# Expert tables converted by DRAM-to-DRAM transfers from GpSimd in a fused RWKV and product-key-expert layer on 8 Trainium2 cores

## The chip, the cores and the metric

The kernel runs on all 8 cores of one Trainium2 chip. Each core works on its own batch element of 2048 tokens and holds its own copy of all weights; the cores do not exchange anything. Cores 0 to 3 are one die and cores 4 to 7 the other. The metric is the device time in microseconds of the slowest core. A core's TensorE is PE in the profile, VectorE is DVE, ScalarE is ACT, GpSimd is POOL and SyncE, which here only issues transfers, is SP. All transfers of a core run on its 16 DMA engines, whichever engine issued them.

## The reference

For one core x is 2048 tokens of 1024 features. What matters for this change is the expert part, which reads two tables of 16,384 rows of 1024 f32 (67 MB each):

```
xn = layernorm(x)
s  = Wo(sigmoid(Wr xr) * wkv(Wk xk, Wv xv))        # a recurrence along the tokens
q  = xn @ Wq.T                                     # 2 halves x 4 heads x 64
sx, ix = top_k(q[0] . keys, 8); sy, iy = top_k(q[1] . keys, 8)
scores, pk = top_k(sx + sy over 8 x 8 pairs, 8);  indices = (ix * 128 + iy)[pk]
down, up = down_embed[indices], up_embed[indices]  # 4 heads x 8 rows per token
w   = silu(sum_d xn * down) * softmax(scores)
mlp = silu(xn @ Wg.T) * (xn @ Wu.T) @ Wd.T         # 4096 wide
out = x + s * silu(mlp + sum_hk w * up)
```

## The kernel before

**Two halves.** The first half computes everything that doesn't need the tables' rows: layernorm and transposes of the 16 token tiles of 128, the k, v and r products, the recurrence, the keys' top 8 and the pairs' top 8 (which give `expi`, 32 row numbers for each token), and the gate and up products of the MLP. The hidden values and the recurrence's output are stored to DRAM (`h1_scr`, printed h_scr in the profile, and `rw_scr`). PE runs 32 units u of this (L575 to L591), each with four pairs of gate and up products. Meanwhile the two tables are converted to bf16 and written side by side into `tabb`, a DRAM tensor of 16,384 rows of 2048 bf16: a row's first 2048 B are the down row and the next 2048 B the up row.

**The second half** takes the 512 groups of (token tile, expert slot) in order. For each, GpSimd gathers 128 rows of `tabb`, one for each partition, 4096 B each, into one of 11 slots of SBUF (L478, 8 rows for each DMA engine). VectorE forms the dot product with the normed tokens (L954 for even groups, L961 for odd ones, whose sum ScalarE makes in L1179), ScalarE takes the silu (L1184), VectorE puts the weight on a diagonal (L915), and PE multiplies that with the up row (L643). The down product of the MLP (L619) and Wo (L636) are laid between the groups, from the stored hidden values and from Wd and Wo tiles that SP loads (L374, L383) and GpSimd casts (L458, L464).

**How the tables are converted.** There are NCH = 256 chunks n of 128 rows of 1024, even n from `downE` and odd n from `upE`. SP loads a chunk (512 KB, `load_tab`, L325) into one of 4 f32 ring buffers; GpSimd casts it into one of 4 bf16 buffers (L446); SP waits for the cast (L340), stores the 256 KB into `tabb` (L341) and loads the chunk four further on into the ring buffer that came free. The first four loads are issued among the token loads (L330 to L334). The ring buffers are also those of the first token tiles.

**What sets the order around it.** All queues are in program order. GpSimd first casts 28 weight tiles (L440), then the 256 chunks, then waits for all stores (L447 to L449), and only then begins with the gathers. Of these the first 6 need only their row numbers; from the 7th on the slots lie where weights of the first half were, so the wait is for the last k, v and r products (L472 to L475); from the 12th on each waits for PE to be done with the slot (L477). SP works off all conversion steps before it comes to the wait for the last k product (L344), the first two token loads of the second half (L336), a row of waits for the end of the first half (L348 to L362), and the Wd loads. ScalarE issues its own weight loads and the stores of hidden values.

Of the kernel before, what the change touches and what calls it, by code (L numbers as in the profile page):

```python
# [26 lines left out]
NU = NB * KC  # L27
RING = 4
NCH = 2 * NEXP // 128
NSLOT = 11  # L30
NG = 32
NW0 = 28
# [40 lines left out]
def ts(i, n=128):  # L73
    return slice(i * n, (i + 1) * n)


def build():
# [58 lines left out]
    def b16(off, n):  # L136
        return ar_b[:, off // 2:off // 2 + n]
# [4 lines left out]
    ring = [f32(A_RING + s * 4096, 1024) for s in range(RING)]  # L142
    xin = ring + [f32(A_MIX + 8192 + i * 4096, 1024) for i in range(4)]
    x_at = (0, 1, 2, 3, 4, 5, 6, 7, 0, 1, 2, 3, 6, 7, 0, 1)
    tout = [b16(A_TOUT + s * 2048, 1024) for s in range(RING)]
    wk_m = [b16(A_WK + m * 2048, 1024) for m in range(KC)]
    wv_m = [b16(A_WV + m * 2048, 1024) for m in range(KC)]
    wr_m = [b16(A_WR + m * 2048, 1024) for m in range(KC)]
# [61 lines left out]

    ld_vec, ld_keys = sem("ld_vec"), sem("ld_keys")
    ld_x = [sem("ld_x%d" % i) for i in range(8)]
    ld_ring = [sem("ld_ring%d" % i) for i in range(RING)]
    st_tab = [sem("st_tab%d" % i) for i in range(RING)]
    ld_pre = [sem("ld_pre%d" % i) for i in range(8)]
    ld_gu = [sem("ld_gu%d" % i) for i in range(2)]
    st_h1 = [sem("st_h1_%d" % i) for i in range(4)]
# [6 lines left out]
    ld_xt = [sem("ld_xt%d" % i) for i in range(4)]  # L224
    st_out = [sem("st_out%d" % i) for i in range(4)]

    pool_iota, pool_pre, pool_cast, pool_d = (sem("pool_" + n) for n in ("iota", "pre", "cast", "d"))

    pe_tr, pe_k, pe_v, pe_r, pe_q, pe_sim, pe_g, pe_u, pe_up, pe_h1, pe_wd, pe_wo = (
        sem("pe_" + n) for n in ("tr", "k", "v", "r", "q", "sim", "g", "u", "up", "h1", "wd", "wo"))  # L230
# [88 lines left out]
    def sync_prog(e):  # L319
        def load_x(t):  # L320
            e.dma_start(out=xin[x_at[t]], in_=d_x[ts(t), :]).then_inc(ld_x[x_at[t]], 16)

        def load_tab(n):
            s = (n + 2) % RING
            e.dma_start(out=ring[s], in_=(d_down, d_up)[n % 2][ts(n // 2), :]).then_inc(ld_ring[s], 16)  # L325

        for t in range(8):
            load_x(t)

        for t, load, n in ((0, load_x, 8), (1, load_x, 9), (2, load_x, 10), (3, load_x, 11), (6, load_x, 12),  # L330
                           (7, load_x, 13), (8, load_x, 14), (9, load_x, 15), (10, load_tab, 0), (11, load_tab, 1),
                           (14, load_tab, 2), (15, load_tab, 3)):
            e.wait_ge(dv_xnt, t + 1)
            load(n)  # L334
        def load_xt(t):
            e.dma_start(out=xt[t % 4], in_=d_x[ts(t), :]).then_inc(ld_xt[t % 4], 16)  # L336

        for n in range(NCH):
            s = n % RING
            e.wait_ge(pool_cast, n + 1)  # L340
            e.dma_start(out=d_tabb[ts(n // 2), ts(n % 2, 1024)], in_=tout[s]).then_inc(st_tab[s], 16)  # L341
            if n + RING < NCH:
                load_tab(n + RING)
        e.wait_ge(pe_k, NU)  # L344
        load_xt(0)
        load_xt(1)
# [83 lines left out]
    def gpsimd_prog(e):  # L430
        e.iota(out=c_identf, pattern=[[1, 128]], base=0, channel_multiplier=-1,
               allow_small_or_imprecise_dtypes=True).then_inc(pool_iota, 1)
        e.iota(out=c_iota[:], pattern=[[1, 8]], base=0, channel_multiplier=0,
               allow_small_or_imprecise_dtypes=True).then_inc(pool_iota, 1)
        for half in (0, 64):
            e.dma_start(out=keys_t[half:half + 64, :], in_=d_keys).then_inc(ld_keys, 16)
        for c in range(NW0):
            d, w, m = pre_order[c]
            e.wait_ge(ld_pre[c % 8], 16 * (c // 8 + 1))
            e.tensor_copy(out=w[m], in_=pre_st[c % 8]).then_inc(pool_pre, 1)  # L440
        for n in range(NCH):
            s = n % RING
            e.wait_ge(ld_ring[(n + 2) % RING], 16 * (n // RING + 1))
            if n >= RING:
                e.wait_ge(st_tab[s], 16 * (n // RING))
            e.tensor_copy(out=tout[s], in_=ring[(n + 2) % RING]).then_inc(pool_cast, 1)  # L446
        for s in range(RING):  # L447
            e.wait_ge(st_tab[s], 16 * (NCH // RING))
        e.wait_ge(pool_cast, NCH)  # L449

        def cast_d(c):
            if c < NIC:
                e.wait_ge(ld_d[c % 4], 16 * (c // 4 + 1))
                if c == 0:
                    e.wait_ge(pe_q, 4 * NB)
                    e.wait_ge(pe_u, 4 * NIC)
                    e.wait_ge(ac_gu, 2 * NIC)
                e.tensor_copy(out=wd_ic[c], in_=wd_st[c % 4]).then_inc(pool_d, 1)  # L458
            else:
                c -= NIC  # L460
                e.wait_ge(ld_o[wo_at[c]], 16 * (wo_at[:c].count(wo_at[c]) + 1))
                if c in (0, 6):
                    e.wait_ge(pool_d, NIC + c)
                e.tensor_copy(out=wo_c[c], in_=wo_st[wo_at[c]]).then_inc(pool_d, 1)  # L464

        cast_after = {18 + 3 * c // 2: c for c in range(NDW - 1)}
        cast_after[86] = NDW - 1
        for t in range(NT):
            e.wait_ge(dv_idx, t + 1)
            for j in range(32):  # L470
                n = t * 32 + j
                if n == 6:  # L472
                    e.wait_ge(pe_k, NU)
                    e.wait_ge(pe_v, NU)
                    e.wait_ge(pe_r, NU)  # L475
                if n >= NSLOT:
                    e.wait_ge(pe_up, n - NSLOT + 1)  # L477
                e.indirect_dma_start(  # L478
                    out=gslot[n % NSLOT], out_offset=None, in_=d_tabb,
                    in_offset=IndirectOffsetOnAxis(ap=expi[:, n:n + 1], axis=0)).then_inc(gath[n % NSLOT], 16)  # L480
                if n in cast_after:
                    cast_d(cast_after[n])
# [776 lines left out]
```

## Time and profile before

Three runs took 1882.11, 1885.3 and 1886.22 us (median 1885.3). The profiled execution has a span of 1921.3 us on its slowest core, core 1; the durations below are that execution's.

| | us or share |
|---|---|
| median of the runs | 1885.3 |
| span of the profiled execution, slowest core | 1921.3 |
| PE busy | 1338.9 (70%) |
| DVE busy | 1347.2 (70%) |
| ACT busy | 861.6 (45%) |
| POOL busy | 952.2 (50%) |
| share of the software queue q0 (issued by POOL) in the 16 DMA engines' span | 43.8% |
| share of q1 (issued by SP) | 43.2% |
| share of q10 (issued by ACT) | 11.5% |

Busy shares are averages over both halves. The slices show where each engine works; the DMA row gives the mean busy share of the 16 DMA engines in tenths. A queue's share is the time that its packets took, over the span of 16 engines; a packet of this kernel is one table row or one tile row, and each transfer has 16 small ones beside it that count its completion.

### The profile page before, as it was taken

The page shows a single profiled execution, that of the slowest core. Times are in us where ns is not written, and L with a number is a line of the kernel's source. Part 1 is how long each engine was busy: PE and PEld are TensorE (multiplying, and loading weights), DVE is VectorE, ACT ScalarE, POOL GpSimd, SP SyncE. Part 2 cuts the span into 40 slices and gives each one's busy share as a digit, 9 for nine tenths or more (in the row PEclk, how much of TensorE's full clock was granted, in tenths as well). Part 3 has the DMA queues.
Part 4 walks back from the last instruction along what each step waited for, and adds up shares of the span by engine and source line. Part 5 has one row for each costly group of instructions (what it writes and reads, how often), then busy time and mean ns, then how long its engine had stood idle before and what let it go on. Part 6 is the DMA issues. An engine that isn't in the chain of part 4 may idle for free.

```text
span 1921.3 us, 24716 instructions; the slowest of 8 cores (1876.5 to 1921.3 us)
## 1 busy us (share of the span) xinstructions
PE 1338.9 (70%) x5504; PEld 513.7 (27%) x5504; DVE 1347.2 (70%) x2827; ACT 861.6 (45%) x1666; POOL 952.2 (50%) x844
## 2 busy tenths in 40 slices
PE   1288978987899879981333666768566876667666
PEld 1133423433344334430000122223122322222222
DVE  5758787888778887881654766767566766667777
ACT  2545564555455554540322343434344444444444
POOL 2533343333333333344657765646556556655663
PEclk9889999999899989996555678879988998998898
DMA  9999999999999999999999999999999999999998
GB/s 291 308 312 315 309 311 319 306 303 302 291 314 304 307 303 308 304 305 281 321 328 322 305 328 316 318 307 318 313 318 323 311 315 325 319 316 314 325 321 284
DMA packets 202000, 597.54 MB, mean 311 GB/s; under 512 B 20864, under 2 KB 41344, under 8 KB 201856
## 3 DMA queue, kind: packets, MB, share of 16 engines
q0 software_dynamic: 73888, 268.73, 43.8%
q1 hardware_dynamic: 93456, 263.23, 43.2%
q10 hardware_dynamic: 34512, 63.99, 11.5%
q8 instruction: 49, 0.80, 0.2%
q14 instruction: 95, 0.78, 0.1%
HBM read 504.91 MB, written 91.23 MB: 310 GB/s over the span
## 4 chain that ended last, share of the span: by engine, by line
DMA 70%; POOL 8%; issue 8%; PE 7%; DVE 4%; ACT 2%; SPq 1%; ACTq 0%; DVEq 0%; POOLq 0%
DMA arena<-downE 31%; DMA arena<-tabb,expi 27%; DMA arena<-upE 5%; POOL arena L446 4%; POOL arena L478 3%; DMA arena<-wkS 3%; DMA arena<-wdT 2%; PE ps_a L643 1%; ACT arena L1179 1%; DVE arena L954 1%; PE ps_b L619 1%; SPq L341 1%; DMA arena<-wrS 1%; DVE arena L961 1%; PE ps_a L619 1%
## 5 line engine op out<-in xcount | busy, mean ns | idle before, releaser
L478 POOL DMA_INDIRECT arena<-tabb,expi x512 | 578.9, 1131 | 363.6 <-PE ps_a L643 114.1
L446 POOL CAST arena<-arena 128x1024 bf16<-128x1024 f32 x256 | 293.8, 1149 | 517.9 <-DMA arena<-downE 268.9
L954 DVE SCALAR_TENSOR_TENSOR arena<-arena 128x1024 bf16<-128x1024 bf16 x256 | 322.7, 1260 | 186.0 <-DMA arena<-tabb,expi 161.6
L1179 ACT ACTIVATE arena<-arena 128x1024 bf16<-128x1024 bf16 x256 | 270.5, 1057 | 336.1 <-DVE arena L961 271.6
L498 PE MATMUL ps_b<-arena 128*128 128x512 bf16 x1024 | 250.9, 388 | 41.2 <-ACT arena L1090 41.2
L643 PE MATMUL ps_a<-arena 128*128 128x512 bf16 x384 | 137.8, 448 | 183.9 <-DVE arena L915 165.3
L961 DVE TENSOR_TENSOR arena<-arena 128x1024 bf16<-128x1024 bf16 x256 | 178.2, 696 | 112.8 <-DMA arena<-tabb,expi 95.2
L498 PE MATMUL ps_c<-arena 128*128 128x512 bf16 x1024 | 245.6, 383 | 14.7 <-DVE arena L857 14.6
L1184 ACT ACTIVATE wfin<-dots 128x1 f32<-128x1 f32 x512 | 100.5, 203 | 253.0 <-DVE arena L954 195.2
L643 PE MATMUL ps_d<-arena 128*128 128x512 bf16 x320 | 119.4, 464 | 128.4 <-DVE arena L915 107.9
L915 DVE TENSOR_SCALAR arena<-c_identb,wfin,probs 128x128 bf16<-128x128 bf16 x512 | 177.0, 346 | 30.5 <-ACT wfin L1184 22.3
L857 DVE TENSOR_TENSOR arena<-arena,ps_c 128x512 bf16<-128x512 bf16 x128 | 85.2, 680 | 122.0 <-PE ps_c L498 102.1
L643 PE MATMUL ps_b<-arena 128*128 128x512 bf16 x320 | 105.3, 413 | 87.6 <-DVE arena L915 72.7
L1090 ACT ACTIVATE arena<-ps_b 128x512 bf16<-128x512 f32 x128 | 73.4, 596 | 197.5 <-PE ps_b L498 189.5
L498 PE MATMUL ps_a<-arena 128*128 128x512 bf16 x512 | 129.9, 400 | 36.8 <-ACT arena L1059 21.6
L498 PEld LDWEIGHTS ps_b<-arena 128*128 128x128 bf16 x1024 | 97.9, 99 | 173.2 <-issue 63.3
L498 PEld LDWEIGHTS ps_c<-arena 128*128 128x128 bf16 x1024 | 99.4, 98 | 144.8 <-issue 29.6
L619 PE MATMUL ps_a<-arena 128*128 128x512 bf16 x384 | 117.0, 420 | 0.0
L643 PEld LDWEIGHTS ps_a<-arena 128*128 128x128 bf16 x384 | 29.2, 100 | 280.6 <-issue 272.8
L498 PE MATMUL ps_d<-arena 128*128 128x512 bf16 x384 | 94.3, 394 | 12.0 <-ACT arena L1139 12.0
L619 PE MATMUL ps_d<-arena 128*128 128x512 bf16 x320 | 99.1, 420 | 0.0
L619 PE MATMUL ps_b<-arena 128*128 128x512 bf16 x320 | 95.3, 409 | 0.0
(102 smaller groups left out, 1619.7 us busy)
## 6 DMA issues: line engine op xcount, KB each, us to landing
arena<-downE SPq DMA_DIRECT2D x128, 512.0 KB, 10.9
arena<-upE SPq DMA_DIRECT2D x128, 512.0 KB, 11.3
tabb<-arena SPq DMA_DIRECT2D x256, 256.0 KB, 9.4
arena<-x_nat SPq DMA_DIRECT2D x32, 512.0 KB, 14.5
arena<-wgS ACTq DMA_DIRECT2D x32, 512.0 KB, 9.4
arena<-wuS ACTq DMA_DIRECT2D x32, 512.0 KB, 9.4
arena<-wdT SPq DMA_DIRECT2D x32, 512.0 KB, 10.8
arena<-h_scr SPq DMA_DIRECT2D x32, 352.0 KB
```

The source lines that it names most:

```text
L446: e.tensor_copy(out=tout[s], in_=ring[(n + 2) % RING]).then_inc(pool_cast, 1)
L478: e.indirect_dma_start(out=gslot[n % NSLOT], out_offset=None, in_=d_tabb, in_offset=IndirectOffsetOnAxis(ap=expi[:, n:n + 1], axis=0)).the ...
L498: mm = e.matmul(out, w[:, ts(kc)], rhs(kc), start=(kc == 0), stop=(kc == KC - 1))
L619: mm = e.matmul(ps_e[t % 3][:, ts(n, 512)], lhsT, wd_ic[ic][:, ts(n, 512)], start=(ic == 0 and wd_tiles[w] == (w,)), stop=(ic == NIC - 1 a ...
L643: mm = e.matmul(ps_e[w % 3][:, ts(n, 512)], diag[g % 4], gslot[slot][:, 1024 + n * 512:1536 + n * 512], start=(g == 0 and wd_tiles.get(w) ...
L857: e.tensor_tensor(out=h1_part(n), in0=h1_part(n), in1=ps_u[n % 2].rearrange("p (t n) -> p t n", t=4), op=ALU.mult).then_inc(dv_h1, 1)
L915: e.tensor_scalar(out=diag[n % 4], in0=c_identb[:], scalar1=wfin[:, g:g + 1], scalar2=probs[:, n:n + 1], op0=ALU.mult, op1=ALU.mult).then_ ...
L954: e.scalar_tensor_tensor(out=gslot[slot][:, 0:1024], in0=gslot[slot][:, 0:1024], scalar=1.0, in1=xnl, op0=ALU.mult, op1=ALU.mult, accum_ou ...
L961: e.tensor_tensor(out=pdot[q % 2], in0=gslot[slot][:, 0:1024], in1=xnl, op=ALU.mult).then_inc(dv_prod, 1)
L1090: e.activation(out=h1_part(n), in_=ps_g[n % 2].rearrange("p (t n) -> p t n", t=4), func=AF.Silu).then_inc(ac_sg, 1)
L1179: e.activation(out=pdot[q % 2], in_=pdot[q % 2], func=AF.Copy, accum_out=dots[:, g:g + 1]).then_inc(ac_dots, 1)
L1184: e.activation(out=wfin[:, g:g + 1], in_=dots[:, g:g + 1], func=AF.Silu).then_inc(ac_silu, 1)
```

## The change

GpSimd issues one transfer from DRAM to DRAM for each chunk, from the f32 table straight into the bf16 half row of `tabb`, with the cast done on the way. SP's loads and stores of the tables, GpSimd's casts, and the bf16 buffers go. The 8 semaphores `st_tab` let 8 such transfers be under way: transfer n waits until transfer n - 8 has landed. GpSimd waits for all of them before the gathers, as it did for the stores.

```
+NCAST = 8
-    tout = [b16(A_TOUT + s * 2048, 1024) for s in range(RING)]
...
-        for t, load, n in ((0, load_x, 8), (1, load_x, 9), (2, load_x, 10), (3, load_x, 11), (6, load_x, 12),
-                           (7, load_x, 13), (8, load_x, 14), (9, load_x, 15), (10, load_tab, 0), (11, load_tab, 1),
-                           (14, load_tab, 2), (15, load_tab, 3)):
+        for t, n in ((0, 8), (1, 9), (2, 10), (3, 11), (6, 12), (7, 13), (8, 14), (9, 15)):
             e.wait_ge(dv_xnt, t + 1)
-            load(n)
+            load_x(n)
...
-        for n in range(NCH):
-            s = n % RING
-            e.wait_ge(pool_cast, n + 1)
-            e.dma_start(out=d_tabb[ts(n // 2), ts(n % 2, 1024)], in_=tout[s]).then_inc(st_tab[s], 16)
-            if n + RING < NCH:
-                load_tab(n + RING)
         e.wait_ge(pe_k, NU)
...
         for n in range(NCH):
-            s = n % RING
-            e.wait_ge(ld_ring[(n + 2) % RING], 16 * (n // RING + 1))
-            if n >= RING:
-                e.wait_ge(st_tab[s], 16 * (n // RING))
-            e.tensor_copy(out=tout[s], in_=ring[(n + 2) % RING]).then_inc(pool_cast, 1)
-        for s in range(RING):
-            e.wait_ge(st_tab[s], 16 * (NCH // RING))
-        e.wait_ge(pool_cast, NCH)
+            s = n % NCAST
+            if n >= NCAST:
+                e.wait_ge(st_tab[s], 16 * (n // NCAST))
+            e.dma_start(out=d_tabb[ts(n // 2), ts(n % 2, 1024)],
+                        in_=(d_down, d_up)[n % 2][ts(n // 2), :]).then_inc(st_tab[s], 16)
+        for s in range(NCAST):
+            e.wait_ge(st_tab[s], 16 * (NCH // NCAST))
```

GpSimd's program before, from the keys to the first Wd cast (arena is the one SBUF tensor that holds all tiles; xN is a repeat of the row):

```order
L436 DMA arena<-keysP 64x1024 x2
L440 CAST arena<-arena 128x1024 x28
L446 CAST arena<-arena 128x1024 x256
L478 DMA arena<-tabb,expi 128x2048 x19
L458 CAST arena<-arena 128x1024
```

GpSimd's program now, the same place, first where the transfers begin and then where they end:

```order
L424 DMA arena<-keysP 64x1024 x2
L428 CAST arena<-arena 128x1024 x28
L433 DMA tabb<-downE 128x1024
L433 DMA tabb<-upE 128x1024
L465 DMA arena<-tabb,expi 128x2048 x19
L445 CAST arena<-arena 128x1024
```

The 256 casts between weight casts and gathers have become 256 transfers (128 pairs of the two L433 rows); nothing else moved on GpSimd.

SP's program before, at the end of the conversion:

```order
L325 DMA arena<-upE 128x1024
L341 DMA tabb<-arena 128x1024 x4
L336 DMA arena<-x_nat 128x1024 x3
L374 DMA arena<-wdT 128x1024 x16
L336 DMA arena<-x_nat 128x1024
L366 DMA arena<-h_scr 128x1408 x3
```

SP's program now, from its first row of transfers:

```order
L320 DMA arena<-x_nat 128x1024 x16
L330 DMA arena<-x_nat 128x1024 x3
L362 DMA arena<-wdT 128x1024 x16
L330 DMA arena<-x_nat 128x1024
L354 DMA arena<-h_scr 128x1408 x3
```

The 16 token loads of the first half are now followed by the token and Wd loads of the second half; 256 loads and 256 stores between them are gone. The order of PE, DVE and ACT is the same as before.

## Rows read from the trace of the kernel before

**Rows 1.** The page's 40 slices, DMA engines' share and traffic, core 1:
```profile
DMA  9999999999999999999999999999999999999998
GB/s 291 308 312 315 309 311 319 306 303 302 291 314 304 307 303 308 304 305 281 321 328 322 305 328 316 318 307 318 313 318 323 311 315 325 319 316 314 325 321 284
```

**Rows 2.** The page's chain that ended last, shares of the span:
```profile
DMA arena<-downE 31%; DMA arena<-tabb,expi 27%; DMA arena<-upE 5%; POOL arena L446 4%; POOL arena L478 3%; DMA arena<-wkS 3%; DMA arena<-wdT 2%; PE ps_a L643 1%; ACT arena L1179 1%; DVE arena L954 1%; PE ps_b L619 1%; SPq L341 1%; DMA arena<-wrS 1%; DVE arena L961 1%; PE ps_a L619 1%
```

**Rows 3.** Windows: PE, PEld, DVE, ACT, POOL busy us (instructions), PE clock, DMA share, GB/s:
```profile
200.00:300.00 100.00, 82.41 (x366) 34.73 (x365) 85.08 (x186) 59.31 (x81) 38.20 (x31) 0.95 1.01 308
700.00:800.00 100.00, 89.10 (x420) 38.67 (x419) 74.37 (x174) 51.43 (x71) 36.33 (x33) 0.98 1.00 306
900.00:1000.00 100.00, 32.68 (x66) 4.52 (x66) 52.29 (x86) 27.36 (x68) 64.82 (x59) 0.50 0.99 318
```

**Rows 4.** Timeline, DVE's last of the first half (start us, us):
```profile
875.03 0.29 DVE L851 TENSOR_TENSOR probs<-probs,arena 128x128 f32<-128x128 f32 x1
```

**Rows 5.** Timeline, POOL and DVE where the second half begins ([idle before <- releaser]):
```profile
895.79 1.04 POOL L446 CAST arena<-arena 128x1024 bf16<-128x1024 f32 x1 [0.57 <-DMA arena<-upE]
901.26 1.02 POOL L478 DMA_INDIRECT arena<-tabb,expi  x1 [4.43 <-DMA tabb<-arena]
...
903.18 0.85 DVE L942 TENSOR_SCALAR arena<-arena,mv,rstd 128x1024 bf16<-128x1024 f32 x1 [27.86 <-DMA arena<-x_nat]
912.80 1.22 DVE L954 SCALAR_TENSOR_TENSOR arena<-arena 128x1024 bf16<-128x1024 bf16 x1 [8.76 <-DMA arena<-tabb,expi]
```

**Rows 6.** Lines L446 and L857 on core 3 (ns min/median/max, first and last start):
```profile
L446 POOL CAST arena<-arena x256: 1040/1041/2064, 84.8 to 871.1; 128x1024 bf16<-128x1024 f32 x128
...
L857 DVE TENSOR_TENSOR arena<-arena,ps_c x128: 664/680/690, 122.3 to 879.2; 128x512 bf16<-128x512 bf16 x128
```

**Rows 7.** POOL's groups: busy us, mean ns, idle before; last row: L446's starts:
```profile
L478 POOL DMA_INDIRECT arena<-tabb,expi x512 | 578.9, 1131 | 363.6 <-PE ps_a L643 114.1 <-issue 110.9 <-PE ps_b L643 69.6
L446 POOL CAST arena<-arena 128x1024 bf16<-128x1024 f32 x256 | 293.8, 1149 | 517.9 <-DMA arena<-downE 268.9 <-DMA arena<-upE 248.7
...
L446 POOL CAST arena<-arena x256: 1040/1041/1992, 85.1 to 895.8; 128x1024 bf16<-128x1024 f32 x128
```

**Rows 8.** Waits of SP's queue (us in total, times, longest):
```profile
SPq L340 <- POOL arena L446: 550.7, 253, 6.0
```

**Rows 9.** Timeline of SP's queue at the end of the conversion:
```profile
897.31 2.12 SPq L336 DMA_DIRECT2D arena<-x_nat  x3
899.48 2.43 SPq L374 DMA_DIRECT2D arena<-wdT  x4
```

**Rows 10.** DMA queues from 200 to 800 us (packets, MB, share of 16 engines):
```profile
DMA packets 78064, 183.44 MB, mean 306 GB/s; under 512 B 7181, under 2 KB 25081, under 8 KB 78012
...
q1 hardware_dynamic: 52585, 143.61, 77.2%
q10 hardware_dynamic: 25427, 39.23, 23.4%
```

**Rows 11.** DMA queues from 7 to 13 us, the keys' transfers:
```profile
q0 software_dynamic: 144, 0.26, 27.4%
```

**Rows 12.** DMA queues from 1300 to 1600 us, the gathers:
```profile
q0 software_dynamic: 22354, 81.40, 85.7%
```

**Rows 13.** Spans of cores 1 and 3:
```profile
core 1: 1921.3 us, clock 0.878
...
core 3: 1889.6 us, clock 0.880
```

**Rows 14.** DVE's groups from 100 to 850 us, and a wait of ACT:
```profile
L745 DVE TENSOR_TENSOR arena<-arena 128x512 f32<-128x512 f32 x31 | 33.1, 1066 | 3.2
...
L748 DVE TENSOR_TENSOR arena<-arena,ps_a 128x512 f32<-128x512 f32 x31 | 21.2, 684 | 0.5
...
ACT arena L1066 <- DVE arena L745: 29.4, 24, 2.4
```

More of the change, by code:

```diff
@@ L212, in build @@
     ld_x = [sem("ld_x%d" % i) for i in range(8)]
-    ld_ring = [sem("ld_ring%d" % i) for i in range(RING)]
-    st_tab = [sem("st_tab%d" % i) for i in range(RING)]
+    st_tab = [sem("st_tab%d" % i) for i in range(NCAST)]
     ld_pre = [sem("ld_pre%d" % i) for i in range(8)]
@@ L225, in build @@
     st_out = [sem("st_out%d" % i) for i in range(4)]
-    pool_iota, pool_pre, pool_cast, pool_d = (sem("pool_" + n) for n in ("iota", "pre", "cast", "d"))
+    pool_iota, pool_pre, pool_d = (sem("pool_" + n) for n in ("iota", "pre", "d"))
     pe_tr, pe_k, pe_v, pe_r, pe_q, pe_sim, pe_g, pe_u, pe_up, pe_h1, pe_wd, pe_wo = (
@@ L321, in load_x @@
             e.dma_start(out=xin[x_at[t]], in_=d_x[ts(t), :]).then_inc(ld_x[x_at[t]], 16)
-        def load_tab(n):
-            s = (n + 2) % RING
-            e.dma_start(out=ring[s], in_=(d_down, d_up)[n % 2][ts(n // 2), :]).then_inc(ld_ring[s], 16)
         for t in range(8):
             load_x(t)
-        for t, load, n in ((0, load_x, 8), (1, load_x, 9), (2, load_x, 10), (3, load_x, 11), (6, load_x, 12),
-                           (7, load_x, 13), (8, load_x, 14), (9, load_x, 15), (10, load_tab, 0), (11, load_tab, 1),
-                           (14, load_tab, 2), (15, load_tab, 3)):
+        for t, n in ((0, 8), (1, 9), (2, 10), (3, 11), (6, 12), (7, 13), (8, 14), (9, 15)):
             e.wait_ge(dv_xnt, t + 1)
-            load(n)
+            load_x(n)
         def load_xt(t):
             e.dma_start(out=xt[t % 4], in_=d_x[ts(t), :]).then_inc(ld_xt[t % 4], 16)
-        for n in range(NCH):
-            s = n % RING
-            e.wait_ge(pool_cast, n + 1)
-            e.dma_start(out=d_tabb[ts(n // 2), ts(n % 2, 1024)], in_=tout[s]).then_inc(st_tab[s], 16)
-            if n + RING < NCH:
-                load_tab(n + RING)
         e.wait_ge(pe_k, NU)
```

## The prediction

> **What bounds the kernel now.** I read the page from the top: the busy shares, then the 40 slices, then the chain. The reader is to see that no engine is full, and that the row of the 16 DMA engines stands at 9 in all but one slice, at 281 to 328 GB/s whatever PE does [rows 1]. The chain says the same: the table loads are 31 + 5% of it, the gathers 27% [rows 2]. So transfers bound both halves of the program.
>
> The windows come next. From 200 to 800 us the DMA share is 1.00 to 1.01 at 306 to 308 GB/s, with PE busy 82 to 89%. From 900 to 1000 us it is 0.99 at 318 GB/s, with PE busy only 33% and its clock granted at 0.50 (1.2 of 2.4 GHz) [rows 3]. In the first half there is thus a second limit just below the DMA one.
>
> Last, the seam between the halves, in order of time on core 1. VectorE, last to finish, is free at 875.3 us [rows 4]. GpSimd still casts until 896.8 us, waits 4.43 us for the last store, and issues the first gather at 901.26 us. VectorE sits idle for 27.86 and 8.76 us until tokens and first gather have landed, and starts its first dot product at 912.80 us [rows 5]. Conversion is the last of the first half by some 25 us on this core. On core 3 it isn't: last cast at 871.1 us, last dense product at 879.2 us [rows 6].
>
> **The change part by part.** *Removed on GpSimd:* 256 casts, 293.8 us busy [rows 7], which waited 268.9 + 248.7 us for the loads [rows 7]. GpSimd was not the bound, so the casts themselves give nothing directly. *Added there:* 256 issues. The nearest row is the indirect issue of 128 rows, 1.13 us [rows 7]; 256 x 1.13 = 290 us, against 812 us from 85.1 to 896.8, or 3.17 us a transfer. That is hidden by the transfers themselves. If the issue took over 3.17 us it would be the bound.
>
> *Removed on SP:* 256 loads, 256 stores and the 550.7 us of waiting for casts [rows 8]. SP then stands at the wait for the last k matmuls, ahead of the token loads. In before these and the first Wd loads go out at 897.3 and 899.5 us [rows 9]; now they go when the dense part ends, at about 876 us on core 1, even if conversion still runs. The four table loads issued ahead of the first cast go as well. The first transfer leaves at 85 us, when the first cast started; the queues are full until then, so I cost this at nothing (3 us at most, one transfer).
>
> *The main term* is what one table row costs a DMA engine. From 200 to 800 us the SP queue holds 77.2% of 16 engines: 0.772 x 600 x 16 = 7411 us for 143.61 MB, that is 23,374 rows loaded (4096 B) and stored (2048 B), so **317 ns a row** with its share of completion packets [rows 10]. In all 32,768 rows, 2048 for each engine: 649 us of its first 900. After the change a row is one packet, read as 4096 B and written as 2048 B. No row of the trace shows a transfer from DRAM to DRAM. Three rows come near:
> - The keys are read by GpSimd as f32 and land as bf16 in SBUF: 128 rows of 1024 in 27.4% of 6 us x 16 = 26.3 us, 205 ns each [rows 11]. Casting itself is hence not slow.
> - A gathered row of 4096 B, no cast: 0.857 x 300 x 16 = 4114 us for 19,873 rows, 207 ns [rows 12]. The store part of the 317 ns is then about 110 ns.
> - So the low end is 205 ns (the write runs beside the read), and reading and writing one after the other is 205 + 110 = 315 ns, the price of today. The far end is a write that is held up as long as a read, 207 + 207 = 414 ns.
>
> With 2048 rows an engine, 10 ns a row move the end of conversion by 20.5 us. The low end would also ask more of memory: 183.44 MB now take 600 us; with 205 ns they would take (23,374 x 0.205 + 0.234 x 9600) / 16 = 440 us, 417 GB/s, and no slice shows more than 328 [rows 1]. At 290 ns it is 564 us, 325 GB/s, what the best slices reach. I take **290 ns**: read and write may overlap, and memory is what stops them; it also lies nearer to the serial end than to the low one, which suits a transfer that no row shows.
>
> *What is late next.* With 290 ns conversion ends 2048 x 27 ns = 55 us earlier, at about 846 instead of 901 us. Now the dense part is last: six gathers may go at once, the next five when the last r matmuls are done, and the twelfth waits for PE. So at 876 us the 11 slots and the first tokens lie ready, and the second half starts on VectorE at 877 instead of 912.8 us. As DMA bounds the second half, what counts is its work: 1921.3 - 897.3 = 1024 us now, less 11 gathers (11 x 8 rows x 207 ns = 18 us) and two token tiles (3 us): 1003. New end 876 + 1003 + 1 = 1880, **41 us less** on core 1. Any price of at most 297 ns (conversion over by 860, the gathers landed by 876) gives the same. On core 3 the dense part ends at 879.2 + 5.6 = 885, its first gather left at about 877 (871.1 + 1.04 + 4.43, an estimate by core 1), so its second half had 1889.6 - 877 = 1012 us of work, less 21: 1876, 13 us less.
>
> *Against which time.* The profiled execution ran 1921.3 us on its slowest core, 36 above the median of 1885.3; core 3 took 1889.6 [rows 13]. The runs' slowest core is thus about as long as core 3 here, and I can't see whether it has core 1's late conversion. Between 41 and 13 to 20 I take 30: **1855 us**, 1838 to 1872 with the ends.
>
> *Gains kept for the range.* While GpSimd cast, VectorE's f32 sum with both inputs in SBUF (L745) took 1066 ns, a product of the same shape with one input in PSUM 684 ns [rows 14]. If the casts are the reason, up to 382 ns x 31 = 12 us of VectorE go from the dense part; ScalarE waited 29.4 us for the first kind [rows 14]. VectorE is not the bound there; I take 0, up to 10.
>
> **The rivals.**
> 1. *Memory, not the engines, sets the pace.* The same bytes are read and written, and 306 GB/s is near 318, which is moved by reads alone [rows 3]. Then packets stretch to fill the time: 317 ns again, conversion ends near 900, DMA is never idle, and the time stays: **1885** (311 to 323 ns: 1873 to 1897). Against it: the second half's 318 GB/s would already give 298 ns.
> 2. *A row from DRAM to DRAM holds its engine longer than load and store did.* Place: the 16 engines, until conversion ends. From 318 ns it is slower, and nothing hides it, since the gathers wait for the last transfer and DMA has no idle time to give. At 350 ns, about midway between 290 and 414, it is 2048 x 33 ns = 68 us: **1953**; at 414 ns 199 us: 2084. For it: no row shows both ends of a packet in DRAM, and a read already waits for memory that the other packets load. Against it: stores cost 110 ns at most, so writing is cheap here. The Trainium skill (DMA: Bandwidth & Descriptors, Latency and other measured facts) gives 207 to 214 GB/s each way for copies within HBM; by that a 4096 B row would be an estimated 306 to 317 ns (16 x 4096 B over the rate) without other traffic, so that 0 to 22 us would be saved, and less than nothing with other traffic. No row here shows such a copy.
> 3. *The change gives more than the seam.* Cover gone for VectorE as above, the dense part itself shorter by 10 us: **1825 to 1838**.
>
> **How the numbers follow.** Forecast (255 to 309 ns) 0.54; rival 1 0.16, of it 0.05 faster, 0.08 the same, 0.03 slower; rival 2 0.25; rival 3 0.05. About 0.2%, 4 us, is what a measurement here can tell from no change. Faster: 0.54 + 0.05 + 0.05 = 0.64; same 0.08; slower 0.03 + 0.25 = 0.28. The range goes from 1830 (rival 3's middle) to 1945, rival 2 up to 346 ns; beyond lie about 0.13 above and 0.03 below. The forecast's own range is 1838 to 1872.
>
> **What would show it.** In the profile after: table transfers on the software queue, one packet a row; its share times 16 engines over its rows gives the price, 290 against 205, 317 or 350. Last transfer landed near 846 us, first gather before VectorE's last dense product, first dot product near 877, and idle DMA slices between. VectorE's L745 near 684 ns would show the casts' cover. It is wrong if the DMA row stays at 9 up to a first dot product later than 913 us (rival 2), or at 913 (rival 1), or if GpSimd's issues come over 3 us apart without its waiting for a transfer.

## The result, and the profile after

The changed kernel is slower: 1922.3 us (median of 4 runs, 1908.5 to 1947.8) against 1884.8 (4 runs, 1882.1 to 1886.2), ratio 1.0157, 95% interval 1.0104 to 1.0209. Two later comparisons on other chips gave 1.0146 [1.0076, 1.0215] and 1.0158 [1.0122, 1.0194]. The kernel before itself took 1884.8, 1924.5, 1890.6, 1932.0 and 1900.8 us (medians) in the five comparisons, so only ratios on one chip are compared. In some executions the cores of one die, or two of them, show a lower granted clock than the others and take longer; rows here are taken from cores that do not.

A trap first: the span of core 1 fell, from 1921.3 us [rows 13] to 1906.9. Both are single executions, the first well above its kernel's median and the second below. Hence the seam has to be compared, and on one chip (below).

Transfers where the conversion was, core 1, 200 to 800 us. First the queues (packets, MB, share of 16 engines), then issues (count, KB each, median us to landing):

```profile
q0 software_dynamic: 28552, 51.99, 78.6%
q10 hardware_dynamic: 24078, 36.42, 21.8%
...
tabb<-downE POOLq DMA_DIRECT2D x99, 256.0 KB, 24.0
...
arena<-wgS ACTq DMA_DIRECT2D x22, 512.0 KB, 16.6
arena<-wuS ACTq DMA_DIRECT2D x22, 512.0 KB, 18.2
h_scr<-arena ACTq DMA_DIRECT2D x17, 512.0 KB, 27.7
```

The reader sees the price: 0.786 x 9600 us over 51.99 MB / 2048 B = 25,386 rows is 297 ns a row, against 317 for load and store [rows 10]. The queue counts a casting row by the 2048 B written; read and written, the 600 us moved 3 x 51.99 + 36.42 = 192 MB, 321 GB/s (314 to 332 GB/s over the cores of all variants with full engines, by the same sum). The second thing to see is how late ScalarE's weights (wgS, wuS) land. The page's slices, as [rows 1]:

```profile
DMA  9999999999999999991699999999999999999997
GB/s 298 253 145 147 154 153 143 150 164 148 146 153 151 162 129 137 143 189 66 211 324 331 338 303 327 330 323 324 321 319 331 324 316 328 332 324 337 324 327 291
```

From the third slice to the 18th the 129 to 189 GB/s come of that way of counting. New is the hole of two slices (1 and 6 tenths), some 860 to 950 us: the engines have little to do. The chain, as [rows 2]:

```profile
DMA arena<-tabb,expi 32%; DMA arena<-wuS 9%; DMA arena<-wgS 6%; PE ps_b L485 5%; PE ps_c L485 4%; PE ps_a L485 2%; PE ps_d L485 2%; POOL arena L465 2%; ACT arena L1015 2%; DVE arena L683 1%; ACT arena L991 1%; PE ps_b L630 1%; ACT L1077 1%; DVE arena L941 1%; DMA arena<-wvS 1%
```

The tables' 36% are gone from it; in their place stand the gate and up weights, 15%, and PE's products (L485), those into ps_b and ps_c being the gate and up products that use them. ScalarE's waits from 100 to 950 us (us in total, times, longest):

```profile
ACT arena L991 <- DMA arena<-wuS: 51.7, 11, 10.4
ACT arena L991 <- DMA arena<-wgS: 45.5, 6, 13.4
ACT arena L1077 <- issue: 39.4, 8, 7.7
```

None of these three stood there before. L991 casts a weight tile; its f32 staging has two buffers. L1077 makes the silu that goes into a hidden-value buffer: by the kernel's text it waits for an older store, and the view shows only "issue" (in the run without weight loads below, the view names the store). The seam, POOL's timeline, then DVE's and SP's, as [rows 4, 5, 9]:

```profile
832.04 0.52 POOL L433 DMA_DIRECT2D tabb<-upE  x1 [0.68 <-DMA tabb<-upE]
847.78 1.03 POOL L465 DMA_INDIRECT arena<-tabb,expi  x1 [15.23 <-DMA tabb<-upE]
...
909.09 1.32 POOL L465 DMA_INDIRECT arena<-tabb,expi  x1 [54.20 <-PE ps_d L485]
```

```profile
923.69 0.69 DVE L844 TENSOR_TENSOR arena<-arena,ps_c 128x512 bf16<-128x512 bf16 x1 [1.08 <-PE ps_c L485]
...
929.39 1.23 DVE L941 SCALAR_TENSOR_TENSOR arena<-arena 128x1024 bf16<-128x1024 bf16 x1 [0.18 <-DVE arena L929]
```

```profile
878.11 51.60 SPq L330 DMA_DIRECT2D arena<-x_nat  x3
929.76 2.41 SPq L362 DMA_DIRECT2D arena<-wdT  x4
```

Conversion is over at 847.8 us, 53 earlier than in [rows 5]; six gathers go, then GpSimd waits 54 us for PE. VectorE's last dense product is at 923.7; over all cores it starts at 902 to 924. Before it was at 879.2 on core 3 [rows 6] and at 869.7 on core 1, over all cores at 870 to 882:

```profile
L857 DVE TENSOR_TENSOR arena<-arena,ps_c x128: 662/680/689, 122.0 to 869.7; 128x512 bf16<-128x512 bf16 x128
```

The first dot product follows at once and waits for nothing: the gather of its rows had gone out 82 us before. The window from 850 to 900 us (columns as [rows 3]), VectorE's groups from 100 to 850 us, and a group of GpSimd's:

```profile
850.00:900.00 50.00, 47.71 (x232) 20.96 (x231) 38.44 (x103) 30.06 (x42) 3.82 (x5) 1.00 0.32 115
```

```profile
L732 DVE TENSOR_TENSOR arena<-arena 128x512 f32<-128x512 f32 x28 | 19.4, 692 | 2.9
...
L726 DVE TENSOR_TENSOR_SCAN arena<-c_vec,arena 128x512 f32<-128x512 f32 x28 | 36.0, 1285 | 4.9 <-DVE arena L718 3.8 <-DVE arena L721 1.1
```

```profile
L433 POOL DMA_DIRECT2D tabb<-downE x128 | 66.1, 517 | 296.3 <-DMA tabb<-downE 295.5
```

PE is full for 50 us with the engines at 0.32: work that is late, not transfers. VectorE's f32 sum (L732, before L745) took 692 ns (1066 in [rows 14]). An issue costs GpSimd 0.52 us, not the 1.13 I took from the gathers.

### The profile page after: what moved, and what is told of

Its sections match the earlier page's. It is cut to its first block, busy times and chain, and to the rows that moved or that the text cites. A ratio compares the mean times of both kernels' runs of the same rounds, so it can differ in the third digit from the quotient of the medians.

```text
span 1906.9 us, 23687 instructions; the slowest of 8 cores (1885.5 to 1906.9 us)
## 1 busy us (share of the span) xinstructions
PE 1338.0 (70%) x5504; PEld 519.4 (27%) x5504; DVE 1248.4 (65%) x2827; ACT 862.3 (45%) x1666; POOL 802.2 (42%) x844
## 4 chain that ended last, share of the span: by engine, by line
DMA 51%; PE 17%; issue 10%; ACT 10%; DVE 8%; POOL 2%; ACTq 1%; DVEq 0%; SPq 0%; POOLq 0%
DMA arena<-tabb,expi 32%; DMA arena<-wuS 9%; DMA arena<-wgS 6%; PE ps_b L485 5%; PE ps_c L485 4%; PE ps_a L485 2%; PE ps_d L485 2%; POOL arena L465 2%; ACT arena L1015 2%; DVE arena L683 1%; ACT arena L991 1%; PE ps_b L630 1%; ACT L1077 1%; DVE arena L941 1%; DMA arena<-wvS 1%
## 5 line engine op out<-in xcount | busy, mean ns | idle before, releaser
L465 POOL DMA_INDIRECT arena<-tabb,expi x512 | 593.1, 1158 | 395.2 <-PE ps_a L630 102.0
L485 PE MATMUL ps_b<-arena 128*128 128x512 bf16 x1024 | 260.5, 400 | 102.3 <-ACT arena L1077 102.1
L485 PE MATMUL ps_c<-arena 128*128 128x512 bf16 x1024 | 250.5, 388 | 0.9 <-DVE arena L844 0.9
L630 PE MATMUL ps_a<-arena 128*128 128x512 bf16 x384 | 136.8, 447 | 128.2 <-DVE arena L902 127.6
L433 POOL DMA_DIRECT2D tabb<-upE x128 | 66.1, 517 | 324.9 <-DMA tabb<-upE 315.9
L433 POOL DMA_DIRECT2D tabb<-downE x128 | 66.1, 517 | 296.3 <-DMA tabb<-downE 295.5
L630 PE MATMUL ps_b<-arena 128*128 128x512 bf16 x320 | 105.9, 416 | 85.1 <-DVE arena L902 84.2
L485 PEld LDWEIGHTS ps_b<-arena 128*128 128x128 bf16 x1024 | 99.3, 100 | 240.3 <-issue 136.4
L1077 ACT ACTIVATE arena<-ps_b 128x512 bf16<-128x512 f32 x128 | 73.2, 596 | 172.9 <-PE ps_b L485 127.4
L485 PE MATMUL ps_a<-arena 128*128 128x512 bf16 x512 | 123.9, 386 | 32.9 <-ACT arena L1046 24.6
L485 PEld LDWEIGHTS ps_c<-arena 128*128 128x128 bf16 x1024 | 102.1, 100 | 132.7 <-issue 18.7
L991 ACT ACTIVATE arena<-arena 128x1024 bf16<-128x1024 f32 x64 | 67.5, 1055 | 107.3 <-DMA arena<-wgS 55.0
L606 PE MATMUL ps_a<-arena 128*128 128x512 bf16 x384 | 113.9, 411 | 0.0
L485 PE MATMUL ps_d<-arena 128*128 128x512 bf16 x384 | 94.0, 393 | 12.9 <-ACT arena L1126 12.9
```

Of the source, the lines that this page charges most:

```text
L433: e.dma_start(out=d_tabb[ts(n // 2), ts(n % 2, 1024)], in_=(d_down, d_up)[n % 2][ts(n // 2), :]).then_inc(st_tab[s], 16)
L465: e.indirect_dma_start(out=gslot[n % NSLOT], out_offset=None, in_=d_tabb, in_offset=IndirectOffsetOnAxis(ap=expi[:, n:n + 1], axis=0)).the ...
L485: mm = e.matmul(out, w[:, ts(kc)], rhs(kc), start=(kc == 0), stop=(kc == KC - 1))
L606: mm = e.matmul(ps_e[t % 3][:, ts(n, 512)], lhsT, wd_ic[ic][:, ts(n, 512)], start=(ic == 0 and wd_tiles[w] == (w,)), stop=(ic == NIC - 1 a ...
L630: mm = e.matmul(ps_e[w % 3][:, ts(n, 512)], diag[g % 4], gslot[slot][:, 1024 + n * 512:1536 + n * 512], start=(g == 0 and wd_tiles.get(w) ...
L991: e.activation(out=gu_w[c % 8], in_=wst[c % 2], func=AF.Copy).then_inc(ac_gu, 1)
```

## The experiments

*The theory:* up to 8 table transfers under way at once delay all other transfers; the weight loads, with two buffers, come too late for ScalarE, and the dense part ends late. *Rivals:* the engines being full delays them, whatever the number under way (turns between queues); or the weights are held up in ScalarE's own queue, behind its stores; or the dense part is late for another reason.

**Only the number under way.** The edit, for 2, 3, 4 and 6 (the last wait adapted where 256 isn't a multiple):

```
-NCAST = 8
+NCAST = 2
```

> The changed kernel with 2 instead of 8 table transfers under way. In the changed kernel the gate and up weight loads land after 15 to 16 us (9.4 before), ScalarE waits 107 us for them and the dense part ends at 924 instead of 870 us, while the conversion is over at 847. Theory 1 (turns): on each DMA engine the packets of GpSimd's and ScalarE's queues take turns one by one, so a weight row waits for one table packet of 293 ns, however many stand in GpSimd's queue. Then with 2 under way (16 rows an engine) the landing stays at 13 to 16 us as long as the queue never runs dry, and the time stays within 1% of the changed kernel (1910 to 1940). Theory 2 (backlog): the 8 transfers stand ahead of the weight loads. Then the landing falls towards 9 us or less, the dense part ends near 875 and the time is below 1885, unless the conversion itself becomes late. Either way, if 2 are too few to fill the engines, the DMA share falls below 1 and the conversion ends later than 847.

> The changed kernel with 3 table transfers under way. With 8, 4 and 2 the conversion was over at 847, 855 and about 955 us, the weight loads landed after 17 to 19, 13.6 and 7 us, and the dense part ended at about 925, 863 and 900 (the last on a die at the lower clock). Backlog theory: weight loads land after 9 to 11 us, the dense part ends at 830 to 850, but the engines begin to run dry (share 0.92 to 1.0) and the conversion ends at 865 to 890; the seam is now the conversion's, and the time is between that with 4 (0.986 of the kernel before) and that of the kernel before. If the turns alone counted, landing and time would be those of 8.

> The changed kernel with 4 instead of 8 table transfers under way. With 8 the weight loads landed after 15 to 16 us, with 2 after 7 us, but then the DMA engines ran dry (share 0.80 to 0.86) and the conversion ended at 950. Theory 2 (backlog: the weight loads land later the more table transfers stand in the engines): landing at 9 to 12 us, weights waited for less than half as long as with 8, dense part over at 875 to 895, conversion over at 850 to 870, time 1 to 2% below the changed kernel. Theory 1 (turns, the depth does not matter while the queue is never empty): landing 14 to 16 us and the time of the changed kernel within 0.5%.

> The changed kernel with 6 table transfers under way. Backlog theory: between 8 and 4: weight loads land after 15 to 17 us, ScalarE waits 70 to 90 us for them, the dense part ends at 885 to 905, and the time is 0.995 to 1.008 of the kernel before. If 8 is beyond some limit of the queue rather than simply deeper, 6 is as good as 4 (0.984 to 0.99).

| under way | ratio to before [95%] | wgS, wuS land after, us | h_scr | last dense product | first gather |
|---|---|---|---|---|---|
| 2 | 1.039 [1.0254, 1.0526] | 6.9, 7.2 | 9.3 | 811 to 815 | 928 to 952 |
| 3 | 0.9922 [0.9886, 0.9958] | 8.4, 10.9 | 14.6 | 810 to 816 | 878 to 887 |
| 4 | 0.9859 [0.9796, 0.9922] | 13.7, 13.5 | 22.8 | 844 to 873 | 842 to 858 |
| 6 | 1.0016 [0.998, 1.0052] | 17.4, 17.2 | 29.8 | 915 to 922 | 850 to 865 |
| 8 (changed kernel) | 1.0157 [1.0104, 1.0209] | 16.6, 18.2 | 27.7 | 902 to 924 | 832 to 848 |

The landings are those of core 6 for 2, 4 and 6, core 1 for 3 and 8, from 200 to 800 us; seam times go over all cores (4 to 7 for 2). The rows come from four comparisons on different chips, so their ratios are set side by side with care: 6 and 8 hardly differ in landings and seam, and yet by 0.014 in ratio. With 6 the time from the first dot product to the end was 1008 us on core 1, against 978 in the profile of the changed kernel, and 6 and 8 were not run on one chip. What the table supports is the growth of landings and dense ends from 3 to 6, and that 3 and 4 are faster than the kernel before, 2 and 8 slower. Three under way, core 1, DMA view from 200 to 800 us and the lines of the last dense product and the gathers (ns min/median/max, first and last start):

```profile
DMA packets 53214, 91.13 MB, mean 152 GB/s; under 512 B 4428, under 2 KB 22274, under 8 KB 53164
...
q0 software_dynamic: 27265, 49.64, 74.4%
q10 hardware_dynamic: 25611, 39.84, 24.6%
...
arena<-wgS ACTq DMA_DIRECT2D x25, 512.0 KB, 8.4
arena<-wuS ACTq DMA_DIRECT2D x25, 512.0 KB, 10.9
h_scr<-arena ACTq DMA_DIRECT2D x17, 512.0 KB, 14.6
```

```profile
L844 DVE TENSOR_TENSOR arena<-arena,ps_c x128: 665/686/690, 120.8 to 812.2; 128x512 bf16<-128x512 bf16 x128
```

```profile
L465 POOL DMA_INDIRECT arena<-tabb,expi x512: 936/993/2112, 879.7 to 1863.3; - x171
```

The queues' shares sum to 99%, as full as with 8; yet the weights land after 8.4 and 10.9 us, and no wait for weights is left. So the turns rival falls as the whole explanation: with full engines the landing still follows the number under way. With 4, both ends of the first half meet; core 6, ScalarE's waits from 100 to 950 us:

```profile
ACT arena L991 <- DMA arena<-wuS: 35.7, 7, 9.8
ACT arena L991 <- DMA arena<-wgS: 23.8, 4, 9.1
ACT arena L1077 <- issue: 10.4, 3, 5.8
```

With 2 the engines aren't filled, and conversion becomes the last; core 6, window:

```profile
200.00:800.00 600.00, 547.15 (x2578) 240.30 (x2577) 443.55 (x1190) 351.89 (x487) 90.71 (x176) 1.00 0.88 146
```

The table transfers' own landing is the number under way times the time of one: with 8, 8 x 600 us / 197 transfers = 24.4 us, 24.0 measured.

**Another queue, more buffers.** With 8 under way. One edit has SP issue the gate and up weights, so that ScalarE's stores can't stand ahead of them; one gives them six staging buffers (the four ring buffers, now unused, beside the two), on ScalarE's queue; then both together, and both with 4 under way.

```
+        # SP
+        for c in range(2 * NIC):
+            ...
+            e.dma_start(out=wst[c % 2], ...).then_inc(ld_gu[c % 2], 16)
```

```
+    gst = wst + [ring[2], ring[3], ring[0], ring[1]]
```

> The changed kernel with the 64 gate and up weight loads issued by SP instead of ScalarE, still two ahead. SP's queue is then a third one on each DMA engine, and a weight load no longer stands behind the stores of hidden values (32 packets of 1024 B an engine) on ScalarE's queue. Theory 1 (turns): a weight load of 8 rows an engine needs 8 turns of about 230 + 293 + 55 ns, some 5 us: landing 5 to 8 us, ScalarE's wait for weights below 20 us, dense part over by 880, time 1850 to 1880. Theory 2 (backlog of GpSimd's transfers): nothing changes, landing stays at 15 us and the time at 1910 to 1940. Theory 3 (the second half or the DRAM-to-DRAM rows themselves cost the time): time within 1% of the changed kernel even if the waits go.

> The changed kernel with six instead of two staging buffers for gate and up weights (four more in the token ring, free after the last token tile), so ScalarE issues a load six casts ahead. If the late weights alone hold up the dense part, their wait goes (below 20 us) although each load still lands after 15 us or more, the dense part ends at 880 to 890 and the time is 1855 to 1885; what is left is the wait for the stores of hidden values (39 us, these land after 27 us instead of 13.7). If something else slows the dense part, the time stays at 1910 to 1940.

> The changed kernel with gate and up weight loads on SP and six staging buffers, 8 table transfers under way. On SP alone they landed after 13.3 us and the dense part ended at 850 to 855; six buffers alone left ScalarE waiting 44 us for the stores of hidden values, with a dense end at 885 to 895. If late weights are all that is left of the cause, this one ends the dense part no later than SP alone (850 to 860), the seam is set by the conversion (865 to 875), and the time is within 0.5% of SP alone (0.985 to 0.992 of the kernel before). If depth on its own queue matters more, 0.98.

> As the one with weights on SP and six staging buffers, but with 4 table transfers under way. Backlog theory: stores of hidden values and weight loads land sooner, but the conversion gets a smaller share of the engines while the weight queue is full, and ends 5 to 25 us later; as the dense part is over by 855 already, the time is the same or up to 1% longer than with 8. If the seam is set by the dense part instead, it is shorter.

SP's queue gave 1898.9 against 1924.5 us, 0.9896 [0.9831, 0.9961]; last dense product at 844 to 867, first gather at 856 to 890. The landing was not the 5 to 8 us that I had expected (core 1):

```profile
arena<-wgS SPq DMA_DIRECT2D x25, 512.0 KB, 13.7
arena<-wuS SPq DMA_DIRECT2D x24, 512.0 KB, 14.6
```

Some 3 to 4 us of the 17 are thus ScalarE's own queue; most of the delay also meets a queue that holds nothing else. Six buffers on ScalarE's queue took 1901.7 to 1936.6 us in four executions, against a median of 1924.5, too few for an interval; the last dense product still came at 884 to 895, because the wait only moved to the stores (core 1, 100 to 950 us; L1087 is the changed kernel's L1077):

```profile
ACT arena L1087 <- issue: 56.3, 9, 11.4
...
ACT arena L994 <- DMA arena<-wgS: 3.1, 1, 3.1
```

Both together: 0.9858 [0.9797, 0.9919], dense 830 to 845 and first gather 852 to 856 on cores 0 to 3; with 4 under way 0.9891 [0.9855, 0.9926], dense 808 to 823, gather 858 to 865. So even at 8 under way, weights that are in time make the change a gain, as the theory needs.

**No weight loads at all.** 62 of the 64 gate and up loads are left out, so two weight tiles are used again and again and the MLP's result is not the layer's:

```
-            e.wait_ge(ld_gu[c % 2], ...)
+            if c < 2: e.wait_ge(ld_gu[c % 2], ...)
-            load_gu(c + 2)
```

> The changed kernel (8 table transfers under way) without 62 of its 64 gate and up weight loads: the two first tiles are cast again and again, so this part of the MLP is left out of the computation, and 32.5 MB less are moved. If the late weights are what holds up the dense part, it ends at 815 to 850 instead of 924, with only the stores of hidden values still late. If it is something else (GpSimd's issues, the shared port, the clock), the dense part still ends at 900 or later. The conversion should end some 50 us earlier than 847, since the weights took some 110 ns of 16 engines for each 4096 B less.

It took 1818.1 us in one execution (before: median 1932.0 on that chip). Core 1, line of the last dense product, and a wait of ScalarE:

```profile
L844 DVE TENSOR_TENSOR arena<-arena,ps_c x128: 662/686/689, 110.4 to 806.2; 128x512 bf16<-128x512 bf16 x128
...
ACT arena L1075 <- DMA h_scr<-arena: 29.4, 3, 12.3
```

So the dense part without these loads ends at 798 to 809. In the changed kernel lateness of transfers costs it some 112 to 118 us on core 1 (923.7 less 812.2 with three under way, or less the 806.2 here); by the means over the eight cores it is 100 to 109 (913 less 813 or 803). The first gather came at 746 to 765, as the weights' engine time went too: on core 1 83 us earlier, not the 50 expected. ScalarE's queue moved 22.9 MB less in its 600 us for 13.3% less of the engines, which is 229 ns for each 4096 B, where the expectation had 110.

**Rows of half the length.** Each chunk goes in two transfers of 512 columns. Transfers of 8 chunks may still be under way, so up to 16 of half the size, with the same bytes as before:

```
+                e.wait_ge(st_tab[s], 32 * (n // NCAST))
+            for i in range(2): e.dma_start(out=d_tabb[..., ts(2 * (n % 2) + i, 512)], in_=...[..., ts(i, 512)])
```

> The changed kernel with each table transfer cut into two of half rows (2048 B read, 1024 B written a packet). Theory 1 (turns): a weight row now waits for a packet of half the length, so the weight loads land after 9 to 11 us instead of 15, the dense part ends earlier than 924 by 20 us or more, and the conversion ends later than 847, at 850 to 890, by the fixed part of the doubled number of packets. Time 1880 to 1915. Theory 2 (backlog in bytes): landing stays at 15 us.

1914.1 against 1924.5 us, 0.9963 [0.9926, 1.0]. On core 1 weights landed after 14.1 us and stores after 18.8, where whole rows gave 17 to 18 and 28; the dense part ended at 818 to 823 on cores 0 to 3. But a whole row now cost 0.792 x 9600 / (49.62 MB / 2048 B) = 314 ns, and the first gather came at 881 to 887. So with as many bytes allowed under way the length of a row counts too. This is the direction that turns between the queues would give, though not their 9 to 11 us: turns may be a part of the delay. Why the dense part came out better than with 4 whole ones, at about the same landing of the weights, is open; the stores landed 4 us sooner.

**GpSimd's casts put back.** Three transfers under way, and after each issue from n = 8 on a cast of a ring buffer, as before, whose result nothing reads:

```
+            if n >= 8: e.tensor_copy(out=tout[n % RING], in_=ring[n % RING]).then_inc(pool_cast, 1)
```

> The changed kernel with 3 table transfers under way, where the dense part ended at 812 to 815 us, and with 248 casts of 128x1024 from f32 to bf16 put back on GpSimd, one after each transfer's issue, on token buffers that nobody reads any more (work added, nothing left out). Port theory (GpSimd's casts slow VectorE's operations on SBUF): VectorE's f32 sum takes 900 to 1100 ns again instead of 692, and the dense part ends at 850 to 880. If the SBUF traffic of loads and stores was the reason, the sum stays near 692 ns and the dense part at 812 to 820. The time changes little, as the conversion ends last here (885).

1945.5 against 1900.8 us, 1.0251 [1.0178, 1.0324], where without casts it was 0.9922. The weights land in time (wgS after 9.1 us), but VectorE's scans, its sum (L741) and its last dense product, core 1, read:

```profile
L737 DVE TENSOR_TENSOR_SCAN arena<-c_vec,arena 128x512 f32<-128x512 f32 x27 | 52.7, 1954 | 0.0
L735 DVE TENSOR_TENSOR_SCAN arena<-c_vec,arena 128x512 f32<-128x512 f32 x27 | 48.4, 1791 | 4.8 <-DVE arena L727 3.6 <-DVE arena L730 1.1
...
L741 DVE TENSOR_TENSOR arena<-arena 128x512 f32<-128x512 f32 x27 | 35.9, 1328 | 2.8
```

```profile
L853 DVE TENSOR_TENSOR arena<-arena,ps_c x128: 665/681/690, 120.6 to 946.4; 128x512 bf16<-128x512 bf16 x128
```

That is 134 us later than with three and no casts. So GpSimd's casts alone stretch VectorE, and through it the dense part. How much of this the change gives back isn't measured here, as the casts cost more than in the kernel before: its sum took 1066 ns, and its dense part ended at 870 to 882 with the casts, here at 920 to 946. Why they cost more is open. With three under way the dense part ends 64 us before that of the kernel before (means over the eight cores, 813 and 877), while weights land at about the same time; but there the loads and stores of the tables through SBUF are gone as well as the casts, and the share of each is not shown.

TensorE has a share in both effects. Core 1 from 700 to 800 us, in turn the changed kernel, three under way, three with casts (the kernel before: [rows 3]):

```profile
700.00:800.00 100.00, 77.92 (x333) 32.98 (x332) 65.24 (x171) 54.20 (x77) 19.05 (x37) 0.89 0.99 135
700.00:800.00 100.00, 96.41 (x461) 42.59 (x460) 74.10 (x205) 53.81 (x73) 17.52 (x34) 1.00 0.99 137
700.00:800.00 100.00, 73.45 (x304) 29.77 (x303) 82.28 (x150) 45.84 (x67) 53.11 (x69) 0.86 0.99 131
```

With three under way PE is 96% busy at 1.00 (2.4 GHz) in this stretch, so the products themselves nearly fill it. Where PE stands and waits, its granted clock is lower too: 0.89 and 0.86 are means of stretches at 2.4 and at 1.2 GHz. From 100 to 800 us it was 0.96 before, 0.92 in the changed kernel, 0.99 with three and 0.90 with casts, and a product was busy for 220, 225, 214 and 234 ns on the mean. For some 3000 products these differences are, as an estimate, 35 of the changed kernel's 112 us and 60 of the 134 us; the rest would be waiting. No run separates the two.

**The kernels again, on one chip.** The changed kernel ran beside the first run with 4; then the kernel before, the changed one and the one with 4 ran together on another chip.

> The changed kernel itself, beside the kernel before on the same chip as the experiments of this call. The first comparison gave a ratio of 1.0157 to a kernel before of 1884.8 us; in the last call the kernel before took 1924.5 us and two mends of the changed kernel 0.990 and 0.996 of it. If the kernel before varies from chip to chip while the changed one stays near 1920, the ratio here is 0.99 to 1.005; if the ratio is a property of the change, it is 1.01 to 1.02 again.

> The kernel before, profiled on the same chip as the others of this call; ratio 1. If the prediction's profile was typical of the seam, the conversion ends 0 to 25 us after the dense part and the first dot product comes 10 to 20 us after that, at 880 to 915.

> The changed kernel on the same chip. If the late dense part is the whole loss, its first dot product comes 30 to 45 us later than that of the kernel before on the same core, at 920 to 930, the second half is 10 to 20 us shorter (11 gathers, tokens and Wd loads go early), and the ratio is 1.005 to 1.02. If the second half is longer in the changed kernel, the loss is there.

> The changed kernel with 4 table transfers under way, on the same chip. Ratio to the kernel before 0.980 to 0.992 as in the first comparison; conversion over at 850 to 860, dense part at 855 to 875, first dot product at 865 to 880, 10 to 25 us before that of the kernel before.

Before against itself: 1.0004 [0.9973, 1.0036]. With 4: 0.9916 [0.9893, 0.9939], so the gain stands. In the kernel before the table queue of core 1 and the landings read thus (200 to 800 us):

```profile
q1 hardware_dynamic: 56083, 153.19, 78.7%
...
arena<-wgS ACTq DMA_DIRECT2D x25, 512.0 KB, 9.0
arena<-wuS ACTq DMA_DIRECT2D x24, 512.0 KB, 9.3
h_scr<-arena ACTq DMA_DIRECT2D x17, 512.0 KB, 13.5
```

The first line gives 0.787 x 9600 us over 153.19 MB / 6144 B = 24,933 rows, 303 ns a row for load and store, where the same core had 317 in [rows 10].

And the first and last dot product on core 1, in turn before, changed, with 4:

```profile
L954 DVE SCALAR_TENSOR_TENSOR arena<-arena x256: 1209/1225/2604, 889.6 to 1859.4; 128x1024 bf16<-128x1024 bf16 x128
```

```profile
L941 DVE SCALAR_TENSOR_TENSOR arena<-arena x256: 1209/1225/2771, 924.2 to 1906.4; 128x1024 bf16<-128x1024 bf16 x128
```

```profile
L941 DVE SCALAR_TENSOR_TENSOR arena<-arena x256: 1210/1226/2543, 863.7 to 1848.8; 128x1024 bf16<-128x1024 bf16 x128
```

Means over cores 0 to 3: the first dot product at 894.9, 925.8 and 873.5 us; from there to the end 993, 985 and 993. The changed kernel loses 31 us up to the seam and wins 9 (993.5 less 984.8) behind it, where gathers are ready; with 4 it wins 21. The first gather came at 879.1 before and at 853.4 in the changed kernel (same cores), so conversion was over 26 us earlier.

## Why the prediction was wrong, step by step

- *The price of a row, 290 ns: right.* 297 measured, conversion over at 847.8 (846 forecast), 321 GB/s (325 forecast). Rival 2 (318 ns and more) and rival 1's 317 ns fell with it. That memory is what stops the packets fits the 314 to 332 GB/s of the variants with full engines (3 x the table queue's MB, plus the rest); it was not tested by itself, and rival 1's mechanism did not fall with its price, as its own 318 GB/s gave 298 ns.
- *"2048 x 27 ns = 55 us earlier": too large by half.* The 317 ns are the price of the dearest core in one execution. By the same sum the eight cores had 306 to 317 ns there (mean 310) and 303 to 315 in the repeated run (mean 308); the changed kernel has 287 to 300 (mean 295). That is some 13 ns a row, 27 us. On core 1 the 53 us came out, on cores 0 to 3 of one chip 26.
- *Issues on GpSimd, hidden: right,* at half the cost taken.
- *"Now the dense part is last": right, but "So at 876 us ... the second half starts on VectorE at 877" is the step that failed.* The first dot product came at 929.4 on core 1, 52 us later than forecast, and the 41 us forecast as won became a loss. I kept the dense part's end of before. But its weights and stores run in the same engines as the tables; beside the ring of four chunks the weights landed after 9 us. With 8 transfers always under way they land after 17 to 18 and the stores after 28, and the dense part ends at 902 to 924. That ScalarE had no wait for weights before showed only that 9 us were enough; nothing of what would come at 17 was weighed. No rival had it: the slower rivals lay in the price, while the loss came from the depth. The signs of being wrong missed it too, as for a first dot product later than 913 they took the DMA row to stay at 9; it did not.
- *"VectorE is not the bound there; I take 0, up to 10": wrong by its size.* Without casts and with weights in time the dense part ends at 810 to 816 (three under way), some 60 us before the 870 to 884 of the kernel before in its two profiles. The prediction saw the sum's 382 ns a piece, but not the scans (1382 and 1664 ns before, on core 1 of the repeated run; 1285 and 1260 after), and took ScalarE's 29 us of waiting for all that hung on VectorE.
- *Conversion last by 25 us on core 1: true of that execution only.* In the repeated run of the kernel before, core 1's last dense product is at 883.9 us and its first gather at 863.6. There was less at the seam to win than 41 us.

So two effects of opposite sign lay in the dense part, each larger than what the conversion won: some 64 us won and some 100 lost to late transfers, by the means over the eight cores. That casts cost the dense part time through VectorE is shown by the casts put back; that they are all of the 64 us is not. The second outweighs the first with 8 under way; with 4 both ends meet near 860.

## What to carry to other kernels

Whoever makes a stream of transfers cheaper to issue also sets how many are under way, and here this alone delayed the other transfers of the core: choose the smallest number that keeps the engines full (3 to 4 here, for 1.0157 became 0.986 to 0.992), and look at the landing times and the buffers of the others. An engine that is taken out may have slowed another one: look at the durations of the same instruction with and without it beside. And a stage that is "last next" isn't a fixed time; ask what it shares with what is changed.

## What the runs showed of the hardware

- A row cast from DRAM to DRAM (4096 B to 2048 B) took 287 to 305 ns of an engine on the cores of the runs with 3, 4, 6 and 8 under way, and 0.633 x 9600 / (46.14 MB / 2048 B) = 270 ns at 2 with the engines at 0.88 (core 6). The load and the store apart took 303 to 317.
- Landing of another queue's 512 KB load grew with the table transfers under way: 7, 8 to 11, 14, 17, 17 to 18 us for 2, 3, 4, 6, 8; on a queue of its own still 14 with 8. With rows of half the length, and the bytes of 8 allowed, it was 14. Where in the engines this arises was not settled.
- GpSimd's f32 to bf16 casts stretched VectorE's f32 work in SBUF: a sum from 692 to 1328 ns, scans from 1260 and 1285 to 1954 and 1791 (core 1).
- A direct issue of 128 rows took GpSimd 0.52 us.
